# A two-part kernel of 16-head causal attention and windowed attention layers: scores in two bank pairs in turn, weighting in two halves of one bank, and multiplications of zeros on the matrix engine

**Profile.** One profiled execution on the slowest core, in us unless ns is written; L12 is line 12 of the kernel. 1 busy time (PEld: TensorE's weight loads), 2 busy tenths in 40 slices (PEclk: granted clock), 3 DMA queues, 4 the chain that ended last, 5 costly groups with the idle time before them and its releaser, 6 DMA issues.

```text
span 351.2 us, 7795 instructions; the slowest of 8 cores (342.7 to 351.2 us)
## 1 busy us (share of the span) xinstructions
PE 300.5 (86%) x3010; PEld 221.1 (63%) x3010; DVE 206.8 (59%) x400; ACT 190.7 (54%) x427; POOL 141.1 (40%) x205
## 2 busy tenths in 40 slices
PE   8776879967969887669899999999989999988844
PEld 5543455544547564456768778878778788776733
DVE  4455585326224335425596798968957968686313
ACT  2103162424516545246579786786784877866542
POOL 4408072523314649460254756543542543430000
PEclk9956585566555579858999999999999999999978
DMA  7554140130000050231002011020020020210001
GB/s 143 144 163 93 64 91 7 25 68 4 2 0 6 0 151 0 58 98 43 2 2 62 0 21 46 2 62 0 2 63 3 2 62 2 49 29 2 15 3 30
DMA packets 13829, 14.20 MB, mean 40 GB/s; under 512 B 2272, under 2 KB 11744, under 8 KB 13792
## 3 DMA queue, kind: packets, MB, share of 16 engines
q1 hardware_dynamic: 13792, 13.70, 15.9%
HBM read 5.56 MB, written 0.52 MB: 17 GB/s over the span
## 4 chain that ended last, share of the span: by engine, by line
PE 39%; issue 28%; POOL 21%; DVE 7%; ACT 3%; DMA 1%; POOLq 0%; SPq 0%; ACTq 0%; DVEq 0%
POOL b_heads L907 9%; POOL b_heads L921 5%; PE bank L526 5%; PE quad L489 3%; PE quad L426 3%; DVE b_heads L618 3%; ACT probs L749 2%; PE quad L1089 2%; PE pair L509 2%; PE bank L457 2%; PE pair L512 2%; PE bank L552 2%; PE bank L450 2%; PE quad L1099 2%; PE quad L492 1%
## 5 line engine op out<-in xcount | busy, mean ns | idle before, releaser
L907 POOL TENSOR_TENSOR b_heads<-b_rot_c,b_rot_s 128x256 f32<-128x256 f32 x64 | 46.6, 752 | 47.8 <-DVE b_rot_s L1325 47.6
L749 ACT ACTIVATE probs<-pair 128x768 f32<-128x768 f32 x32 | 25.8, 806 | 49.1 <-PE bank L526 38.6
L1474 ACT ACTIVATE b_p<-quad,b_neg_max 128x128 f32<-128x128 f32 (+1 forms) x128 | 38.9, 408 | 16.1 <-DVE b_neg_max L1301 16.0
L364 POOL TENSOR_SCALAR_AFFINE_SELECT probs<-probs 128x256 f32<-128x256 f32 x64 | 24.9, 413 | 54.4 <-ACT probs L749 54.4
L618 DVE TENSOR_REDUCE b_heads<-quad 128x4 f32<-128x512 f32 (+1 forms) x32 | 29.1, 954 | 28.3 <-PE quad L495 28.3
L921 POOL TENSOR_TENSOR b_heads<-b_heads,b_rep 128x512 f32<-128x512 f32 x16 | 26.5, 1670 | 20.6 <-DMA b_rep<-b_rn 20.5
L1099 PE MATMUL quad<-ident,b_p 128*128 128x128 f32 x192 | 29.8, 288 | 4.3 <-ACT b_p L1474 3.8
L1296 DVE TENSOR_REDUCE b_row_max<-quad 128x4 f32<-128x512 f32 (+1 forms) x32 | 24.8, 818 | 11.4 <-PE quad L1089 11.3
L1099 PEld LDWEIGHTS quad<-ident,b_p 128*128 128x128 f32 x192 | 22.6, 145 | 12.2 <-ACT b_p L1474 10.2
L1310 DVE COPY probs<-quad 128x320 f32<-128x320 f32 x48 | 22.0, 486 | 9.5 <-PE quad L1099 9.1
L1089 PE MATMUL quad<-b_heads,b_heads 32*128 32x192 f32 (+1 forms) x512 | 24.2, 330 | 0.0
(11 more groups left out here) (231 smaller groups left out, 753.5 us busy)
## 6 DMA issues: line engine op xcount, KB each, us to landing
b_rep<-b_rn SPq DMA_DIRECT2D x32, 128.0 KB, 2.7
stacks<-parts SPq DMA_DIRECT2D x24, 128.0 KB, 2.5
early<-c_w_dram SPq DMA_DIRECT2D x2, 342.0 KB, 3.0
xa<-L_attn_x_dram SPq DMA_DIRECT2D x4, 128.0 KB, 4.9
b_sq_all<-b_w_qk_dram SPq DMA_DIRECT2D x1, 512.0 KB, 4.1
b_rope<-b_rope_dram SPq DMA_DIRECT2D x1, 512.0 KB, 4.8
b_w_o_all<-b_w_o_dram SPq DMA_DIRECT2D x2, 256.0 KB, 2.9
b_raw_w_qk<-b_w_qk_dram SPq DMA_DIRECT2D x1, 512.0 KB, 4.0
```

What stands on the lines that cost most here:

```text
L364: nc.gpsimd.affine_select(out=diag, in_=diag, pattern=[[0, 2], [1, 128]], compare_op=ALU.is_ge, fill=0.0, base=0, channel_multiplier=-1).t ...
L749: nc.scalar.activation(probs[:, at:at + 2, :], pair[:, :, 0:384], ACT.Exp, scale=SCALE_A).then_inc(p_exp, 1)
L907: nc.gpsimd.tensor_tensor(w["heads"][s % 2][u][:, half, :], w["rot_c"][u % 2][:, half, :], w["rot_s"][u % 2][:, 1 - half, :], ALU.add).the ...
L1474: nc.scalar.activation(w["p"][:, h % 4, at:at + n], quad[:, h % 4, cols], ACT.Exp, bias=w["neg_max"][:, i, h:h + 1]).then_inc(s_["p"], 1)
```

**Timings so far.**

| | before |
|---|---|
| time, median of 3 runs | 354.72 us (352.9 to 357.52) |
| profiled execution | 352.9 us, span of its slowest core 351.2 us |
| spans of the 8 cores | 342.7 to 351.2 us |
| mean granted TensorE clock by core | 0.84 to 0.872 |
| PE busy | 300.5 us (86%) |
| DVE busy | 206.8 us (59%) |
| ACT busy | 190.7 us (54%) |
| POOL busy | 141.1 us (40%) |

**Reference program.**

```python
x = L0_attn_x                                   # (32, 256, 128) float32
# block 1: layernorm, 16 heads of width 8, rotary, causal
q, k, v = split((_layernorm(x) @ W_qkv.T).reshape(B, T, 48, 8))
q = _apply_rope(q, cos_sin); k = _apply_rope(k, cos_sin)
scores = einsum('bhqd,bhkd->bhqk', q, k) / sqrt(8)
attn = softmax(where(causal, scores, -inf), axis=-1)
x = x + einsum('bhqk,bhkd->bhqd', attn, v).reshape(B, T, 128) @ W_out.T
# block 2: layernorm, then two layers of: shifted tokens, l2-normed q and k,
# rotary, local attention (window 64), output projection, MLP with gelu
x = x + ffn(_layernorm(x))
```

**Modification.** The scores are made for two heads on every step, in banks 0 and 1 and banks 2 and 3 of `quad` in turn, and their maxima are taken for two heads at a time; the wait of a score is for the maximum two steps earlier. In front of each such score, after its wait, PE multiplies zeros twice (128x256, bf16), except in the first two. The weighting of heads 0 to 7 goes into the first half of `bank4` and that of heads 8 to 15 into the second half, so it no longer waits for the first half to be read; the second chunk of heads moves from step 1 of the next period to step 7, and the last two to steps 1 and 3. The denominators of all 16 heads are shuffled, inverted and multiplied in with one set of instructions for each sequence, and the output projection moves from step 7 to step 6. POOL's causal clearing takes one head's two diagonal blocks per instruction where it took one block of two heads. On ACT and DVE some instructions change places within a step.

```diff
@@ -51,6 +51,7 @@
 DEPTH = 2
 
 STACK_DMAS = 4
+ZEROS = 2
...
@@ -158,9 +159,9 @@
         return ctx.enter_context(nc.semaphore("a_" + name))
 
     early = carve(m["early"], dict(w_qk=(4, 128), w_out=(2, 128), rope_c=(2, T), rope_s=(2, T), xn=(TILES, D), xT0=(T,), xT1=(T,),
-                                   rot_c=(2, T), rot_s=(2, T), qk=(2, T), den=(T,), log_den=(T,), inv_den=(T,), oT=(2, T)))
-    w_qk, w_out, rope_c, rope_s, xn, rot_c, rot_s, qk, den, log_den, inv_den, oT = (
-        early[name] for name in "w_qk w_out rope_c rope_s xn rot_c rot_s qk den log_den inv_den oT".split())
+                                   rot_c=(2, T), rot_s=(2, T), qk=(2, T), den=(2, T), inv_den=(2, T), oT=(2, T)))
+    w_qk, w_out, rope_c, rope_s, xn, rot_c, rot_s, qk, den, inv_den, oT = (
+        early[name] for name in "w_qk w_out rope_c rope_s xn rot_c rot_s qk den inv_den oT".split())
...
-
-            pool.wait_ge(p_exp, count(s, PAIRS, i))
-            at = 2 * i % 8
-            for a in (0, 256):
-                diag = probs[:, at:at + 2, a:a + 128]
-                nc.gpsimd.affine_select(out=diag, in_=diag, pattern=[[0, 2], [1, 128]], compare_op=ALU.is_ge, fill=0.0,
-                                        base=0, channel_multiplier=-1).then_inc(p_set, 1)
+        def mask(s, h):
+
+            pool.wait_ge(p_exp, count(s, PAIRS, h // 2))
+            diag = probs[:, h % 8, :].rearrange("p (a n) -> p a n", n=128)[:, 0:3:2, :]
+            nc.gpsimd.affine_select(out=diag, in_=diag, pattern=[[0, 2], [1, 128]], compare_op=ALU.is_ge, fill=0.0,
+                                    base=0, channel_multiplier=-1).then_inc(p_set, 1)
 
         def norm_apply(s, dst, mv, rs, centred, dst_sem):
 
@@ -389,7 +388,8 @@
             for k in range(STEPS):
                 s, i = pair_at(p, k)
                 if live(s):
-                    mask(s, i)
+                    mask(s, 2 * i)
+                    mask(s, 2 * i + 1)
...
@@ -420,11 +420,14 @@
             period(p)
 
     def tensor(pe, fill):
+        def zeros(bank, n):
+
+            for _ in range(n):
+                nc.tensor.matmul(bank, m["idle"][:, 0:128], m["idle"][:], start=True, stop=True, skip_group_check=True)
+
         def keep_busy(n):
 
-            for _ in range(n):
-                nc.tensor.matmul(quad[:, 3, 0:T], m["idle"][:, 0:128], m["idle"][:], start=True, stop=True,
-                                 skip_group_check=True)
+            zeros(quad[:, 3, 0:T], n)
@@ -471,28 +474,29 @@
             r, buf = slice(32 * j, 32 * j + 32), slots[s % SLOTS]
             return buf[r, c, 1, :], buf[r, c, 0, :]
 
-        def score(s, c):
-
-
-            if c % 2 == 0:
-                pe.wait_ge(slots_in[s % 2][c // 2], 48 * (s // 2 + 1))
-            if c == 0:
+        def score(s, k):
+
+            c, heads = k // 2, (2 * (k % 2), 2 * (k % 2) + 1)
+            if k % 4 == 0:
+                pe.wait_ge(slots_in[s % 2][k // 4], 48 * (s // 2 + 1))
+            if k == 0:
                 pe.wait_ge(key_rows_in[s % SLOTS], 32)
                 if s >= SLOTS:
                     pe.wait_ge(rows_zeroed, 32 * (s - SLOTS + 1))
-            if s > 0 or c > 0:
-                pe.wait_ge(max_set, 2 * count(s, CHUNKS, c - 1))
+            if s > 0 or k > 1:
+                pe.wait_ge(max_set, 2 * count(s, PAIRS, k - 2))
             else:
                 pe.wait_ge(rot_c_set, 1)
-            for j in range(4):
+            zeros(quad[:, heads[0], 0:T], ZEROS if s > 0 or k > 1 else 0)
+            for j in heads:
                 diag = quad[:, j, :].rearrange("p (a n) -> p a n", n=128)[:, 0:4:3, :]
                 nc.tensor.matmul(diag, identb[:], mask_q[:], start=True, stop=False, skip_group_check=True)
-            for j in range(4):
-                q, k = head_qk(s, c, j)
-                nc.tensor.matmul(quad[:, j, 0:FIRST_N], q[:, 0:128], k[:, 0:FIRST_N], start=False, stop=False, skip_group_check=True)
-            for j in range(4):
-                q, k = head_qk(s, c, j)
-                last = nc.tensor.matmul(quad[:, j, T:2 * T], q[:, 128:256], k[:, 0:T], start=False, stop=True,
+            for j in heads:
+                q, k_ = head_qk(s, c, j)
+                nc.tensor.matmul(quad[:, j, 0:FIRST_N], q[:, 0:128], k_[:, 0:FIRST_N], start=False, stop=False, skip_group_check=True)
+            for j in heads:
+                q, k_ = head_qk(s, c, j)
+                last = nc.tensor.matmul(quad[:, j, T:2 * T], q[:, 128:256], k_[:, 0:T], start=False, stop=True,
                                         skip_group_check=True)
             last.then_inc(s_mm, 1)
 
...
@@ -514,22 +516,23 @@
             last.then_inc(p_mm, 1)
 
         def weigh(s, c):
-            pe.wait_ge(p_set, 2 * count(s, PAIRS, 2 * c + 1))
+            pe.wait_ge(p_set, count(s, HA, 4 * c + 3))
             if c == 0:
                 pe.wait_ge(v_set, 2 * count(s, 1))
-            if c == 2 or c == 0 and live(s - 1):
-                pe.wait_ge(oT_set, count(s, 2, c // 2 - 1))
+            if c == 0 and live(s - 1):
+                pe.wait_ge(oT_set, count(s - 1, 1))
             for kt in range(2):
                 for j in range(4):
                     h = 4 * c + j
                     src = probs[:, h % 8, 0:256] if kt == 0 else probs[:, h % 8, 256:384]
-                    last = nc.tensor.matmul(bank_o[32 * j:32 * j + 32, kt * 128:256], v[s % 2][:, kt, h, :], src,
-                                            start=(c % 2 == 0 and kt == 0), stop=(c % 2 == 1 and kt == 1), skip_group_check=True)
+                    at = c // 2 * T
+                    last = nc.tensor.matmul(bank_o[32 * j:32 * j + 32, at + kt * 128:at + T], v[s % 2][:, kt, h, :], src,
+                                            start=(c == 0 and kt == 0), stop=(c % 2 == 1 and kt == 1), skip_group_check=True)
             last.then_inc(o_mm, 1)
...
         def project_out(s):
-            pe.wait_ge(oT_set, count(s, 2, 1))
+            pe.wait_ge(oT_set, count(s, 1))
...
@@ -565,10 +568,10 @@
                     score_t(s, i)
                 if k == 0 and live(p - 1):
                     transpose_max(p - 1)
-                if k % 2 == 0 and live(p):
-                    score(p, k // 2)
-                if live(p - 2) and k in (1, 3, 5):
-                    weigh(p - 2, (k + 1) // 2)
+                if live(p):
+                    score(p, k)
+                if live(p - 2) and k in (1, 3):
+                    weigh(p - 2, (k + 3) // 2)
                 if live(p + 1):
                     if k == 1:
                         transpose_x(p + 1)
@@ -578,10 +581,10 @@
                         project_qk(p + 1)
                 if k == 5 and live(p):
                     project_v(p)
-                if k == 7 and live(p - 2):
+                if k == 6 and live(p - 2):
                     project_out(p - 2)
-                if k == 7 and live(p - 1):
-                    weigh(p - 1, 0)
+                if k in (6, 7) and live(p - 1):
+                    weigh(p - 1, k - 6)
...
-        def row_max(s, c):
-            dve.wait_ge(s_mm, count(s, CHUNKS, c))
-            if c == 0:
+        def row_max(s, k):
+            dve.wait_ge(s_mm, count(s, PAIRS, k))
+            if k == 0:
                 dve.wait_ge(row_max_cleared, 2)
                 if live(s - 2):
                     dve.wait_ge(mT_mm, count(s - 2, 1))
+            c, j = k // 2, 2 * (k % 2)
             for i, cols in enumerate((slice(0, 128), slice(T, 2 * T))):
-                nc.vector.tensor_reduce(row_maxs[s % 2][:, i, c:HA:4], quad[:, :, cols], AX.X, ALU.max).then_inc(max_set, 1)
+                nc.vector.tensor_reduce(row_maxs[s % 2][:, i, c + 4 * j:c + 4 * j + 5:4], quad[:, j:j + 2, cols], AX.X, ALU.max
+                                        ).then_inc(max_set, 1)
...
-        def align_den(s, e):
-
-            dve.wait_ge(o_mm, count(s, 4, 2 * e + 1))
-            if e == 1 or live(s - 1):
-                dve.wait_ge(logd_set, count(s, 2, e - 1))
-            nc.vector.stream_shuffle(den[:], bank_o[:, 0:T], [16 + i % 16 for i in range(32)]).then_inc(den_set, 1)
-
-        def normalize(s, e):
-
-            dve.wait_ge(invd_set, count(s, 2, e))
-            if e == 0 and live(s - 1):
+        def align_den(s):
+
+            dve.wait_ge(o_mm, count(s, 4, 3))
+            if live(s - 1):
+                dve.wait_ge(invd_set, count(s - 1, 1))
+            nc.vector.stream_shuffle(den[:].rearrange("p e t -> p (e t)"), bank_o[:], [16 + i % 16 for i in range(32)]
+                                     ).then_inc(den_set, 1)
+
+        def normalize(s):
+
+            dve.wait_ge(invd_set, count(s, 1))
+            if live(s - 1):
                 dve.wait_ge(out_mm, count(s - 1, 1))
-            nc.vector.tensor_tensor(oT[:, e, :], bank_o[:, 0:T], inv_den[:], ALU.mult).then_inc(oT_set, 1)
+            nc.vector.tensor_tensor(oT[:], bank_o[:].rearrange("p (e t) -> p e t", e=2), inv_den[:], ALU.mult).then_inc(oT_set, 1)
 
...
```

(58 more changed lines are left out.)

**Forecast.** PE, often at half clock, was taken to bound the 16-head attention. Waits -6, zeros +12, zeros filling waits -4 and clock -15 gave -13 us; taking a little less, it predicted 344 us, range 328 to 361.

**Outcome.** Change in run time: +4.5%.

The changed kernel takes 366.67 us (median of 12 runs, 364.59 to 368.56) where the kernel before takes 355.98 us (median of 12, 349.27 to 358.05). The ratio is 1.0448, with a 95% interval of 1.0373 to 1.0524: slower by 4.5%, outside the range of the prediction. Of the kernel before the 12 times lie in two groups, 349.27 to 354.72 us and 357.23 to 358.05 us, and the ratios in this document leave out executions whose two dies differ or that lie over 1.5% above their kernel's fastest, so they can differ from the quotient of the medians, which is 1.030 here. By either measure the change is slower: its fastest time, 364.59 us, lies above the slowest of before, 358.05 us.

The account below looks back on a forecast made before the run.

Parts of the forecast that it names:

- Step 1: 16-head attention, about 32 to 136 us: PE sets the pace, at half clock much of the time; ACT is no limit.
- Step 2: Weighting and output projection: waits for DVE's normalised first half go, 1.5 us per sequence, 6 us in all.
- Step 3: Scores in the 16-head attention: work spread evenly, an exponential behind a score on each step; no time of its own given.
- Step 4: Zeros on PE in the 16-head attention: 60 products cost 9 to 16 us, of which perhaps 4 us fills waits.
- Step 5: Clock in the 16-head attention: denser PE work holds the upper level for perhaps half of some 60 us, giving 15 us.
- worst case: Clock stays low, zeros cost 0.26 us each, time about 360 us; slower by over 2% had chance 0.18.

**Why the prediction was wrong.**

**What the measured outcome comes from.** The prediction was 344 us, a gain. The kernel became slower instead, 366.67 us against 355.98, a ratio of 1.0448 (1.030 by the medians), and the main cause is that the scores were split into two heads per step. The products of four heads lie in four groups of 32 rows of TensorE's array and run at the same time: at the low clock (0.50) four of them take 0.48 us (128 columns) and 0.52 us (256), and two take 0.47 and 0.52 us. Split, the same 128 products keep PE busy 30.7 us instead of 14.1 on the slowest core, in a stretch in which PE sets the pace. With only the split undone, the zeros kept, the kernel took 354.24 us, 0.9985 of the kernel before (0.9898 to 1.0072) and 12 us less than the whole change. The split alone, put on the kernel before, took 360.23 us, a ratio of 1.0274 (1.0182 to 1.0365; 1.010 by the medians). The second cause is the 60 products of zeros, which the split left next to no idle time to hide in: without them the changed kernel took 355.44 us, 11 us less than with them, at 1.0177 of before, so they cost 1.0448 / 1.0177, or 2.7%. Either one taken out of the changed kernel thus brings back about as much as the other; with both out it took 346.87 us.

The Trainium skill has the first cause: "TensorE: Matmul & The Clock Gate", Part 3: Packing small matmuls — row/col tiling, says that matmuls on different row tiles of the array run concurrently and start about 4 ns apart, so that a pack lasts about as long as one matmul. The trace agrees: four together take 0.52 us, two 0.52 us.

**Step 1, PE sets the pace in the 16-head attention, at half clock much of the time: right.** Without the zeros PE is busy 32.00 of 32 us (40 to 72 us) at a clock of 0.50 in the changed order on five of the eight cores, and in the changed kernel ACT's exponentials wait for it.

**Step 2, the waits of the weighting and the projection for DVE's normalisation go, 6 us: right in direction.** On the slowest core of the kernel before they were 6.5 us in four waits, the longest 2.1 us. In the changed kernel none is left, but two waits for POOL's clearing, 3.1 us together, stand in their place. With neither split nor zeros the kernel took 346.87 us, 0.989 of before (0.969 to 1.009), all runs under the fastest of before's. The size isn't pinned down by that interval; 6 us, 1.7%, lies in it.

**Step 3, the even spread of the scores as work of the same size: wrong, and the step that decided.** The prediction had the split down as a better order only, in which an exponential runs behind a score on each step, and gave it no price on PE. Its price at the low clock is 2 x 1.29 - 1.56 = 1.02 us for each of 16 sets of four heads, since a score of two heads holds PE 1.29 us and one of four 1.56 us; that makes 16 us if all of it runs there. As measured the split costs 9 us without the zeros (346.87 to 355.44 us) and 12 us with them (354.24 to 366.67 us). The trace of the kernel before could have told it: there too four score products of 256 columns last 0.53 us together, and two products of the same shape, made for the exponentials, last 0.52 us. The sum took only the mask's rows from that timeline.

```profile
90.18 0.52 PE L512 MATMUL pair<-stacks 32*128 32x256 f32 x2
91.87 0.53 PE L495 MATMUL quad<-stacks 32*128 32x256 f32 x4
```

**Step 4, the zeros cost 9 to 16 us less 4 us in waits: the price right, the refund not borne out.** Sixty of them at 0.20 us each, the 0.40 us per pair of the timeline, are 12 us at the low clock; measured are 9 to 11 us (2.7%, or the difference of the medians). Waits of 4 us for them to fill were not there on five of the eight cores, where PE is busy 32.00 of 32 us without them.

**Step 5, denser work gets the clock back, 15 us: wrong for the split scores.** On the slowest core PE was busy 42.87 of 44 us with the clock at 0.50 throughout. Between 40 and 72 us five of the eight cores stand at 0.50 and the others at 0.52, 0.66 and 0.87, where the kernel without the zeros has 0.50 to 0.55. So the zeros lifted the clock on a few cores but not on the one that sets the time: the spans run from 341.8 us at a mean of 0.914 to 366.8 us at 0.819. With four heads per score the same 60 products of zeros did lift that stretch, from 0.59 to 0.82 over the cores up to 0.83 to 0.93. The split lowers the clock by itself: put alone on the kernel before it brought the stretch from 0.62 to 0.75 down to 0.50 to 0.59. That is a second part of its price, and how much of the loss it makes is not measured apart from the doubled product time. Even where the clock rose, the gain at best paid for the zeros, as far as the times tell: 120 of them in the split kernel gave 355.27 us where none gave 355.44 us, and 361.74 us on another occasion, and with four heads 60 gave 0.9985 of before where none gave 0.989.

The same page of the Trainium skill, "TensorE: Matmul & The Clock Gate", under "What's actually happening", has the clock set by how busy PE has been recently, and the upper level as that of a busy PE. By that rule the stretch that is busy for 42.87 of 44 us should have run at full clock. The trace disagrees with this reading, if PE's busy time in the profile is taken for the page's busy-ness, and the measurement decides.

**The sum with what was measured.** In ratios to the kernel before: the rest of the change 0.989, the split on it 1.0177 / 0.989 = 1.029, the zeros on both 1.0448 / 1.0177 = 1.027; the product is 1.045. Taken in the other order the zeros cost 0.9985 / 0.989 = 1.010 and the split 1.0448 / 0.9985 = 1.046. In the first order the two cost about the same, in the second the split costs the more. They seem to make each other dearer, but with intervals of about one to two hundredths on each ratio that part isn't shown. The prediction's worst case, about 360 us with the clock staying low, had the right condition on the slowest core and lacked the split.

**What stays open.** Why a full PE stays at 0.50 for tens of microseconds on one core and not on another that runs the same program, no run tells: with 120 zeros too two of eight cores stood at 0.50 from 40 to 72 us, busy for all 32.00 us, and the others at 0.71 to 0.94. Nor does a run tell what ends such a stretch, or why the split lowers the clock.

**What to carry to other kernels.**

Before splitting a batch of small matmuls, see which groups of rows it fills: a batch over all four costs hardly more than one over two (0.52 us each here), and halving it about doubles its price on the engine. Read that off the timeline, by the duration of a merged row of four against one of two, and not off mean durations, which stay about the same. Filler on TensorE is a cost that must be earned by the clock; look at the stretch with neither, and if the engine is already busy there without a gap, a small dose buys nothing that one can count on. Look at every core and not at one: the core with the longest low stretch sets the time.

**What the runs showed of the hardware that was not expected.**

TensorE stayed at 1.2 GHz (a granted clock of 0.50) from 28 to 72 us of one core while busy 42.87 of those 44 us, and from 40 to 72 us without a gap on that core and four others. In the same execution other cores rose much earlier (0.87 from 40 to 72 us on one): the eight cores ran the same program at mean clocks of 0.819 to 0.914, and their spans differ by 25 us. With 120 products of zeros the kernel's median was not above that with 60 but below it: 355.27 us on one occasion (351.23 to 366.93) and 361.74 us on another, against 366.67 us. And halving the batch of score products lowered the clock although PE was busier for it: 30.63 of 32 us at 0.50 with the split alone, 29.09 us at 0.66 before, on the slowest core of each.
